# A graph-attention layer pair with a mixture FFN: aggregation rounds issued in two clusters per batch of seven chunks

### Which function is being tuned?

```python
def gat_layer(x, src, dst, W, a_src, a_dst, bias, heads, out_ch):
    xW = (x @ W).reshape(n, heads, out_ch)
    e = leaky_relu(alpha_s[src] + alpha_d[dst], 0.2)
    w = exp(e - m[dst]);  z = segment_sum(w, dst);  alpha = w / z[dst]
    return segment_sum(xW[src] * alpha[:, :, None], dst).reshape(n, heads * out_ch) + bias

x = x + gat2(elu(gat1(layernorm(x))))          # 6250 nodes, 256 features, about 106,000 edges sorted by dst
x = x + ffn(layernorm(x))                      # 8 experts, three 256x256 products each, softmax router
```

### Which lines change?

TensorE's step no longer issues the rounds that fall due at a chunk with that chunk. It issues nothing at most chunks, and at the third chunk of a batch (q = 2) all rounds due at its first three chunks, at the last chunk of a batch (q = 6), all rounds due at the other four. The last unit's last chunk issues what is left. The order of the rounds among themselves, their number, their operands and all semaphore counts are as before; the other engines' programs are untouched. It holds for both layers.

```diff
+CLUSTER = 3
...
+def rounds_issued_at(chunk, last):
+
+    q = chunk % BATCH
+    if chunk == chunks_in(last) - 1 or q == BATCH - 1:
+        first = chunk - q if last and q < CLUSTER else chunk - q + CLUSTER
+    elif q == CLUSTER - 1:
+        first = chunk - q
+    else:
+        return []
+    return [pair for c in range(first, chunk + 1) for pair in rounds_at(c, last)]
...
         def tensor_step(pe, i, c, last):
             jb, q = c // BATCH, c % BATCH
             of_batch = rounds_of_batch(jb, last)
-            for tile, r in rounds_at(c, last):
+            for tile, r in rounds_issued_at(c, last):
                 slot = of_batch.index((tile, r))
```

### What does the profiler show before the change?

One profiled execution on the slowest core, in us unless ns is written; L12 is line 12 of the kernel. 1 busy time (PEld: TensorE's weight loads), 2 busy tenths in 40 slices (PEclk: granted clock), 3 DMA queues, 4 the chain that ended last, 5 costly groups with the idle time before them and its releaser, 6 DMA issues.

```text
span 2802.2 us, 47585 instructions
## 1 busy us (share of the span) xinstructions
PE 1888.0 (67%) x15111; PEld 1210.4 (43%) x15111; DVE 1546.5 (55%) x3853; ACT 866.0 (31%) x1975; POOL 1705.0 (61%) x1736
## 2 busy tenths in 40 slices
PE   1724444454444444441388999989989999899888
PEld 1412221222212222220156666666666666666677
DVE  6845555555555555543456666566565665665552
ACT  1411111111111111111134445445444454454563
POOL 0067777777777777756776757557567565575100
PEclk9957666667666676675689999999999999999995
DMA  3445555555555555545644444444444444444100
GB/s 77 153 119 141 140 138 138 138 137 140 138 140 138 140 138 138 137 103 170 173 129 125 118 116 118 117 114 114 120 124 112 118 118 113 118 115 116 40 1 11
DMA packets 170185, 335.44 MB, mean 120 GB/s; under 512 B 36726, under 2 KB 115144, under 8 KB 170053
## 3 DMA queue, kind: packets, MB, share of 16 engines
q0 software_dynamic: 82176, 228.89, 31.7%
q1 hardware_dynamic: 86836, 104.51, 12.6%
q10 hardware_dynamic: 1060, 0.86, 0.1%
HBM read 314.33 MB, written 20.64 MB: 120 GB/s over the span
## 4 chain that ended last, share of the span: by engine, by line
PE 40%; DVE 5%; issue 4%; POOL 3%; ACT 1%; DMA 1%; DVEq 1%; ACTq 0%; POOLq 0%
PE ps L2171 29%; PE ps L1063 7%; POOL m_gathered_rows L834 3%; DVE m_xr L2146 1%; DVE m_h_lo L2132 1%; ACT m_h_hi L1982 1%; PE ps L2211 1%; PE ps L1042 1%; PE ps L2199 1%; DMA m_gathered_rows<-node_rows,m_gather_index 1%; PE ps L2192 0%; DVE m_onehot L962 0%; DVE m_onehot L978 0%; ACT m_h_f L1980 0%; DVE m_xr L2066 0%
## 5 line engine op out<-in xcount | busy, mean ns | idle before, releaser
L834 POOL DMA_INDIRECT m_gathered_rows<-node_rows,m_gather_index x856 | 876.7, 1024 | 470.2 <-issue 241.7
L834 POOL DMA_INDIRECT gathered_rows_e<-node_rows,gather_index_e x856 | 824.5, 963 | 267.3 <-issue 233.0
L1063 PE MATMUL ps<-gathered_rows_e,onehot_e 128*32 128x260 f32 x3578 | 370.3, 561 | 246.5 <-DVE gathered_rows_e L944 246.5
L1980 ACT ACTIVATE m_h_f<-ps,m_bn_t,m_bn_s 128x512 f32<-128x512 f32 (+1 forms) x416 | 313.5, 754 | 707.6 <-PE ps L2171 700.5
L2132 DVE TENSOR_TENSOR m_h_lo<-m_h_f,m_h_hi 128x512 fp32r<-128x512 f32 (+1 forms) x416 | 272.8, 659 | 459.0 <-ACT m_h_hi L1982 458.6
L1982 ACT ACTIVATE m_h_hi<-ps,m_bn_t,m_bn_s 128x512 fp32r<-128x512 f32 (+1 forms) x416 | 310.5, 746 | 0.0
L1063 PEld LDWEIGHTS ps<-gathered_rows_e,onehot_e 128*32 128x32 f32 x3578 | 136.3, 147 | 386.3 <-issue 350.2
L1063 PE MATMUL ps<-m_gathered_rows,m_onehot 128*32 128x257 f32 x3578 | 281.1, 411 | 24.3 <-DVE m_onehot L978 24.3
L923 DVE TENSOR_TENSOR e_sum_e<-gathered_rows_e,adm_e 128x28 f32<-128x28 f32 (+1 forms) x123 | 23.1, 188 | 483.7 <-DMA gathered_rows_e<-node_rows,gather_index_e 483.7
L1042 PE MATMUL ps<-table_now_e,onehot_t_e 128*128 128x24 bf16 x1024 | 46.6, 178 | 311.9 <-DVE onehot_t_e L903 304.5
L944 DVE TENSOR_TENSOR gathered_rows_e<-gathered_rows_e,ps 128x1820 f32<-128x1820 f32 (+1 forms) x123 | 249.7, 2030 | 0.3 <-ACT ps L859 0.3
(11 more groups left out here) (231 smaller groups left out, 2905.7 us busy)
## 6 DMA issues: line engine op xcount, KB each, us to landing
place_rows_e<-edge_places SPq DMA_DIRECT2D x123, 224.0 KB
m_place_rows<-edge_places SPq DMA_DIRECT2D x123, 224.0 KB, 3.5
gathered_rows_e<-node_rows,gather_index_e POOLq DMA_INDIRECT x856
m_gathered_rows<-node_rows,m_gather_index POOLq DMA_INDIRECT x856
node_rows<-acc SPq DMA_DIRECT2D x49, 132.0 KB, 1.9
node_rows<-acc SPq DMA_DIRECT2D x49, 129.0 KB
m_own<-node_rows SPq DMA_DIRECT2D x12, 516.0 KB
inp_f<-in_x_dram SPq DMA_DIRECT2D x48, 128.0 KB, 2.0
```

Of the source, the lines that this page charges most:

```text
L834: nc.gpsimd.indirect_dma_start(ring[:, c % RING, :], None, rows_dram, bass.IndirectOffsetOnAxis(idx[:, c // HALF, c % HALF:c % HALF + 1], ...
L1063: mm = nc.tensor.matmul(ps[strip, tile % 2, 0:W], onehot[:, jb % 2, slot, j, :], ring[:, chunk_of(tile, j, r) % RING, 0:W], start=j not in ...
L1980: nc.scalar.activation(h_f[:, r % 2, 0:T], product, ACT.Relu, bias=shift, scale=scale).then_inc(s_hf, 1)
```

### How fast was the old version?

| | before |
|---|---|
| median of 3 runs | 2806.84 us |
| profiled execution, its own time | 2804.41 us |
| its span | 2802.2 us |
| PE busy | 1888.0 us, 67% |
| DVE busy | 1546.5 us, 55% |
| ACT busy | 866.0 us, 31% |
| POOL busy | 1705.0 us, 61% |
| 160 to 1160 us (first layer's edges) | PE 458.63, DVE 513.37, POOL 759.66 us busy, granted clock 0.68 |
| 1290 to 2700 us (second layer's edges with the FFN) | PE 1224.88, DVE 829.98, ACT 634.82, POOL 865.08 us busy, granted clock 0.95 |

### What happened to the run time?

The kernel now needs 1.2% less time.

| | before | after |
|---|---|---|
| median | 2806.54 us (2805.7 to 2809.31) | 2770.41 us (2768.34 to 2777.37) |
| ratio, after to before | | 0.9875, 95% interval 0.9859 to 0.9892 |
| span of the profiled execution | 2802.2 us | 2767.5 us |

A forecast was written before the change was run, and what follows sets the result against it. The prediction took GpSimd to bound the first layer and TensorE the second. Over eleven units, 23 to 43 us from spared visits, against about 11 us of lost filling, gave 12 to 32 us less: 2786 us, range 2758 to 2814.

The forecast's parts named there:

- Which engine sets the pace: First layer: GpSimd, so no gain there; second layer: TensorE, busy 1224.88 of 1410 us, so only there queue order matters.
- The price of a visit: TensorE's queue, second layer: turning from FFN products to a round and back costs 0.3 us for each visit saved.
- The number of visits: Second layer, per unit: about 20, up to 26, before and 13 after; 7 to 13 fewer, 2 to 4 us.
- The loss of filling: TensorE's stalls for VectorE, second layer: some two places a unit lose their filling round, 1 us a unit, about 11 us.
- The ring of gathered rows: GpSimd's 35-chunk ring leaves some ten ticks, so releases up to three ticks later cost nothing.
- The way to a slower kernel: Second layer: ScalarE and VectorE chains set the pace; 2 us a unit net, about 2829 us; slower by over 0.2%: 0.17.

### Why was the prediction right, and where its sum was short?

A round here is up to four products of 32 output rows that sum edges into nodes, a visit is one or more rounds in a row between other products in TensorE's queue, a unit is the work on four node tiles, and a tick is the step of one chunk of 128 edges.

**Which engine sets the pace: right.** The prediction put the first layer under GpSimd's gathers and expected nothing there. The gathers still follow each other at 0.3 us, and VectorE's first sum ahead of the second layer's FFN came 1.7 us later than before, not sooner. In the second layer TensorE sets the pace: nine units became 32.5 us shorter, and TensorE's busy time over them fell by 31.2 us with the same 7183 products. That is the main cause: fewer passages between the FFN's full-width products and the rounds' 32-row products, 14 visits a unit instead of 29. That it is the passage was shown by putting it back. With one full-width product of six columns between every two joined rounds the kernel took 2877.97 us against the change's 2770.41; with the same product 32 rows wide, 2775.49. Per insertion that was 0.45 against 0.05 us, and of the 0.45 about 0.22 is such a product's own time (16 records of this kind take 1.77 us in a row), so that 0.23 us is the passage.

**The price of a visit: right.** It was taken as 0.3 us. The timelines give 0.33: 0.13 us in a lone round against a joined one, 0.09 ahead of a visit and 0.11 behind it. The Trainium skill, TensorEngine Tiling (Array Packing), section Key Properties, says that changing the tiling mode drains TensorE, while different tiles can load and multiply in parallel. The traces agree on both: a full-width product between rounds cost 0.23 us beyond its own time, a 32-row one 0.05 us in all, and the records of joined rounds, 257 columns each, take 0.055 us where a full-width record of 256 columns takes 0.12. Width is not all of it, though. An FFN line behind full-width bf16 or float32 products is also 0.09 us late (0.55 us to the next start where 0.46 is usual), so only the 0.13 and the 0.09 ahead, 0.22 us of the 0.33, are shown to go with the width.

**The number of visits: too small.** The prediction had 20 to 26 before and 13 after, 7 to 13 spared. The lower figure came from the 140 idle spells of the weight loader ahead of rounds in seven units, taken as one for each visit; the timeline shows more visits than spells. The timeline has 29 and 14, so 15 were spared. This is the term that was mis-sized: 2 to 4 us a unit was forecast, and 15 x 0.33 us is 4.95.

**The loss of filling: wrong.** The prediction charged about 1 us a unit for places that lose their round. TensorE's waits for VectorE were 85.4 us in nine units before and 84.5 after. The stalls for the low part did grow as feared, from 24 to 36 and by 12.4 us, or 1.4 us a unit. What the prediction did not see is that the waits for VectorE's sums would fall by 11.7 us; why they fell was not isolated. With all rounds of a batch in one place, 9 visits a unit, the two together even fell to 75.8 us, and the kernel took 2736.84 us. So at these cluster sizes the loss of filling took nothing back on balance.

**What it left out: the clock.** The time at 1.2 GHz in nine units rose from 41.0 to 58.0 us. At half the difference that is an estimated 8.5 us, or 0.9 us a unit. It brings the saving down from 4.95 to 4.1 us a unit; 3.6 were measured, and 0.5 us stays open. This goes by one profiled execution of each kernel. The forecast of 2786 us was 16 us too high: its sum ended at 32 us saved, and 36 were measured. That the time still fell well inside the range, 2758 to 2814 us, is in part luck: without the clock's 0.9 us a unit, some 10 us over eleven units, it would by this estimate have been about 2760 us, close to the lower end.

**The ring of gathered rows: right.** The prediction held that GpSimd has room for releases up to three ticks later. They cost nothing: VectorE never waited for gathered rows in the nine units, and GpSimd's own waits for rounds fell from 151.6 to 108.6 us in 1600 to 2400 us, since its time now has to fit into a shorter unit. The room is not large: with all rounds of a batch in one place, up to six ticks late, VectorE waited 90.3 us for gathered rows in its nine units, though that kernel was faster still.

**The way to a slower kernel** (chains through ScalarE and VectorE set the end of a group of FFN products, and each filler taken away is a new stall) did not come about: by the same waits, new stalls for the low part were made up for elsewhere. Issuing the rounds one tick later without joining them took 1.0024 of the time before (1.0014 to 1.0035), so the gain isn't one of a better moment either.

### What carries over to other kernels?

Where small-tile products share TensorE's queue with full-width ones and that queue is the limit, count the passages between the two in the timeline and price one by the distance between starts, not by the modelled lengths. Where a product is inserted to test the price, take off what it costs in a row of its own kind. Joining what lies in between is worth that price each time. Look then at the waits and at the granted clock for what it costs. Where another engine sets the pace, as GpSimd did in the first layer, the same joining is worth nothing.

### What did the runs show that was not expected?

- A single float32 product of 128 rows and six columns between two rounds costs 0.45 us, a ninth of it (0.05 us) when it is 32 rows wide: 102 us over the whole kernel. About half of the 0.45, 0.22 us, is what such a product costs in a row of its own kind too; the other half is the change of width.
- Rounds of four 32-row products of 257 columns cost 0.44 us each when joined, in eight records, that is 0.055 us a record, while a full-width record of 256 columns costs 0.12 us (0.24 for two). That fits narrow products that run beside each other.
- TensorE's time at 1.2 GHz differed by a factor of three between kernels with the same rounds in the same places: 27.3 us in nine units with the 32-row insertions, 81.9 us with the full-width ones. With the rounds one tick later it was 64.8 us against 41.0 before, by the estimate as much as four spared visits a unit give. Each figure is of one profiled execution; how far it varies between executions of one kernel was not looked at.
- Clustering further was better yet: one cluster per batch took 0.9736 of the time before (0.9715 to 0.9758). Half of its gain over the change was fewer visits; the other half was fewer waits and less half-clock time. Why its waits shrink was not isolated. It also made VectorE wait 90.3 us for gathered rows in nine units, where the kernel after had no such wait.
